# Second graph's target scores spread by TensorE into PSUM, score weights by one matmul, second x in one transfer, and a new order of the calls

## The diff under test

The second graph's four rows of target scores are made by TensorE into four PSUM banks, as the first graph's are, and ScalarE makes all of its `side` arrays. Those banks are shared with the sums, so calls of TensorE wait for the sides to have been read. The score columns come from one matmul of the transposed weight, which is loaded beside the weight. The mean's factor 1/N moves into ScalarE's copy. The second graph's x is one transfer; the bias rows come later in the queue. The calls of all engines are put in a new order.

```diff
-        side_far = sb("side_far", [P, T, N], fp8)
-        dst_far = [h1t[far][:], aht[far][:], atht[far][:], x3[far][:].rearrange("p t f -> p (t f)")]
-        dst_ps_of = (bank(0, 0), bank(0, 3), bank(0, 0), bank(far, 0))
+        dst_ps_of = ((bank(0, 0), bank(0, 3), bank(0, 0), bank(far, 0)),
+                     (bank(far, 1), bank(far, 2), bank(far, 0), bank(far, 3)))
+        score_ps = bank(far, B_TOP)[:, 0:2 * HEADS]
...
 @ block.sync
-            def spread_dst():
-                sync.wait_ge(sd_ok, nth(far))
-                sync.dma_start(dst_dram.rearrange("h p t -> p h t"), sd[far][:, 1, :, :]).then_inc(s_dst_out, 16)
-                sync.wait_ge(s_dst_out, 16)
-                for h in range(HEADS):
-                    sync.dma_start(dst_far[h], dst_dram[h].rearrange("p t -> (p t)").partition_broadcast(P)).then_inc(s_dst[h], 16)
-            load_x(0, 0)
-            sync.dma_start(w0c[:, 0:F], w0).then_inc(s_heads_in, 16)
-            load_x(1, 0)
-            load_x(1, 1)
+            sync.dma_start(x_in[0][:, cut_of(0), :], x[0, :, cut_of(0), :]).then_inc(s_x[0][0], 16)
+            sync.dma_start(x_in[1][:], x[1]).then_inc(s_x[1][0], 16)
+            sync.dma_start(edge_in[:], edges_in).then_inc(s_edges_in, 16)
             load_adj_t(0)
-            sync.dma_start(edge_in[:], edges_in).then_inc(s_edges_in, 16)
             sync.dma_start(last_sb[:], last_in).then_inc(s_last_in, 16)
             load_adj_t(1)
+            sync.dma_start(rows_sb[:].rearrange("p a f -> p (a f)"), rows.partition_broadcast(P)).then_inc(s_rows_in, 16)
             load_adj(0)
+            load_adj(1)
             sync.dma_start(w1_sb[:], w1_nodes).then_inc(s_w1, 16)
             sync.dma_start(b1_sb[:], b1).then_inc(s_b1_in, 16)
-            spread_dst()
-            load_adj(1)
...
 @ block.gpsimd, order of the calls
             deviation(0, 0, 1)
-            head_products()
-            head_means()
             deviation(0, 1, 0)
             deviation(0, 1, 1)
-            own_blocks(0)
+            low_values(0, 0)
+            low_values(0, 1)
             edge_parts(0)
-            add_bias(0)
-            low_values(0, 0)
             edge_parts(1)
-            low_values(0, 1)
-            laplace_weights()
-            edge_parts(2)
-            own_blocks(1)
             hi_values(1, 0)
             low_values(1, 0)
             rest_of_values(1, 0)
             hi_values(1, 1)
             low_values(1, 1)
+            rest_of_values(1, 1)
+            add_bias(0)
+            edge_parts(2)
             edge_parts(3)
-            rest_of_values(1, 1)
-            add_bias(1)
             rows_without_edges(0, 0)
             rows_without_edges(0, 1)
             bias_with_edges()
-            centered_weights()
             deviation(1, 0, 0)
             deviation(1, 0, 1)
+            add_bias(1)
             add_b1(0)
             rows_without_edges(1, 0)
+            degree_sums(0)
             rows_without_edges(1, 1)
-            degree_sums(0)
+            degrees(0)
+            node_scales(0)
             deviation(1, 1, 0)
             deviation(1, 1, 1)
-            degrees(0)
+            laplace_weights()
+            centered_weights()
             degree_sums(1)
...
             conv_scale(0, 0)
+            own_blocks(0)
...
             conv_bias(1)
+            own_blocks(1)
...
 @ block.scalar
-            act.dma_start(rows_sb[:].rearrange("p a f -> p (a f)"), rows.partition_broadcast(P)).then_inc(s_heads_in, 16)
+            act.dma_start(heads_sb[:], heads).then_inc(s_heads_in, 16)
+            def score_weights():
+                act.wait_ge(s_wa_ps, 1)
+                A.mul(score_w[:, 0:HEADS], score_ps[:, 0:HEADS], -1.0)
+                A.copy(score_w[:, HEADS:2 * HEADS], score_ps[:, HEADS:2 * HEADS]).then_inc(s_w0, 1)
             def sides(g, h, k):
                 act.wait_ge(sd_ok, nth(g))
-                if g == far:
-                    act.wait_ge(s_dst[h], 16)
-                    scores = dst_far[h].rearrange("p (n t) -> p t n", t=T)
-                else:
-                    act.wait_ge(dst_ps, h + 1)
-                    scores = dst_ps_of[h].rearrange("p (t n) -> p t n", t=T)
+                act.wait_ge(dst_ps[g][h], 1)
+                scores = dst_ps_of[g][h].rearrange("p (t n) -> p t n", t=T)
...
 @ block.vector
-            def far_sides(t):
-                dve.wait_ge(s_dst[FAR_HEAD], 16)
-                dve.wait_ge(sd_ok, nth(far))
-                V.tensor_scalar(side_far[:, t, :].rearrange("p (t n) -> p t n", t=T),
-                                dst_far[FAR_HEAD].rearrange("p (n t) -> p t n", t=T),
-                                sd[far][:, 0, FAR_HEAD, t:t + 1], None, ALU.is_gt, saturate=False).then_inc(side_far_ok, 1)
-            head_weights()
             scores(0)
             low_scores(0)
+            apply0(1, 0)
             apply0(1, 1)
...
             head(0, 3)
-            far_sides(0)
-            far_sides(1)
-            far_sides(2)
...
-            far_sides(3)
...
 @ block.tensor
+            def score_weights():
+                pe.wait_ge(s_heads_in, 16)
+                mm(score_ps, w0_t, score_w, start=True, stop=True).then_inc(s_wa_ps, 1)
             def project(g):
                 if g == 0:
                     pe.wait_ge(s_w0, 1)
-                    pe.wait_ge(s_w0_mean, 1)
-            def dst_rows(h):
+            def dst_rows(g, h):
...
+                elif g == far and h < 2:
+                    pe.wait_ge(hv_ok, nth(far))
+                elif (g, h) == (far, 2):
+                    pe.wait_ge(side_ok, HEADS)
+                elif (g, h) == (far, 3):
+                    pe.wait_ge(top_ok, nth(far))
                 for t in range(T):
-                    last = tr(dst_ps_of[h][:, t * P:(t + 1) * P], sd[0][:, 1, h, t:t + 1].broadcast_to([P, P]), ident[:])
+                    last = tr(dst_ps_of[g][h][:, t * P:(t + 1) * P], sd[g][:, 1, h, t:t + 1].broadcast_to([P, P]), ident[:])
             def no_edges(g, q):
+                pe.wait_ge(hv_ok, nth(g))
+                if g == far:
+                    pe.wait_ge(side_ok, nth(far, 2 * (q + 1), HEADS))
...
             warm_up(8)
+            score_weights()
             h0_transposed(0, 0)
             h0_transposed(0, 1)
             project(0)
+            top_rows(0)
+            dst_rows(0, 0)
             edge_rows()
-            dst_rows(0)
-            top_rows(0)
             h0_transposed(1, 0)
             h0_transposed(1, 1)
+            dst_rows(0, 1)
+            project(1)
             norm_rows()
...
             no_edges(0, 0)
+            dst_rows(1, 0)
             head(0, 0)
+            dst_rows(1, 1)
+            dst_rows(1, 3)
             head(0, 1)
             no_edges(0, 1)
             head(0, 2)
             head(0, 3)
+            dst_rows(1, 2)
             no_edges(1, 0)
-            no_edges(1, 1)
             head(1, 0)
             head(1, 1)
+            no_edges(1, 1)
             head(1, 2)
+            h1_transposed(0)
             head(1, 3)
-            h1_transposed(0)
             product_ah(0)
```

More of the change, by code:

```diff
@@ L44 @@
 MARK = -2.0
-FAR_HEAD = HEADS - 2
 ACT_SET = "natural_log_exp_and_others"
 COLS = F + 2 * HEADS
-ROW_SRC, ROW_DST, ROW_BIAS, ROW_B2 = range(4)
+ROW_BIAS, ROW_B2 = range(2)
 PIECES = ((0, (0, 1), 2), (0, (2, 3), 3), (1, (0, 1), 2), (1, (2,), 3), (1, (3,), 0))
@@ L73, in cut_of, with graph_kernel @@
     return slice(h * HALF, (h + 1) * HALF)
-def graph_kernel(nc, x, adj, adj_t, mask, rows, w0, w1_nodes, edges_in, b1, last_in, out):
+def graph_kernel(nc, x, adj, adj_t, mask, rows, heads, w1_nodes, edges_in, b1, last_in, out):
     ctx = ExitStack()
@@ L92, in graph_kernel @@
         shift_c = sb("shift_c", [P, 1])
[L93 to L97, removed]
+        rows_sb = sb("rows_sb", [P, 2, F])
+        heads_sb = sb("heads_sb", [P, COLS + F])
+        w0c, score_w, w0_t = heads_sb[:, 0:COLS], heads_sb[:, F:COLS], heads_sb[:, COLS:COLS + F]
         w1_sb = sb("w1_sb", [P, RELS, F])
@@ L215, in side_no @@
         def side_no(g, h):
-            return HEADS * g + h - int(g == far and h > FAR_HEAD)
+            return HEADS * g + h
         def sums_of(g, q, a):
@@ L232, in graph_kernel @@
         B_H2T, B_LIN, B_CONV, B_GLT, B_LAP = 0, 2, 0, 2, 0
-        dst_ps_of = (bank(0, 0), bank(0, 3), bank(0, 0), bank(far, 0))
+        dst_ps_of = ((bank(0, 0), bank(0, 3), bank(0, 0), bank(far, 0)),
+                     (bank(far, 1), bank(far, 2), bank(far, 0), bank(far, 3)))
+        score_ps = bank(far, B_TOP)[:, 0:2 * HEADS]
         norm_ps = bank(far, B_TOP)[0:2, 0:2 * F]
-        s_x = [[sem(f"s_x{g}{h}") for h in range(HALVES)] for g in range(GRAPHS)]
+        s_x = [[sem("s_x00"), sem("s_x01")], [sem("s_x1")] * HALVES]
         s_adj = [sem(f"s_adj{g}") for g in range(GRAPHS)]
         s_adj_t = [sem(f"s_adj_t{g}") for g in range(GRAPHS)]
-        s_heads_in, s_edges_in, s_w1, s_b1_in, s_last_in, s_mask = (
```

(140 more changed lines are left out.)

26 lines of the change are left out of this document (6 added, 20 removed).

## The program it belongs to

```python
def _L0_gnn_ref(x, adj, W, a_src, a_dst, bias):
    h = jnp.einsum('bnd,dhf->bnhf', x, W)            # 16 graphs, 512 nodes, 4 heads of 32
    e_src = jnp.einsum('bnhf,hf->bhn', h, a_src)
    e_dst = jnp.einsum('bnhf,hf->bhn', h, a_dst)
    e = jax.nn.leaky_relu(e_dst[:, :, :, None] + e_src[:, :, None, :], 0.2)
    attn = jax.nn.softmax(jnp.where((adj > 0.5)[:, None], e, -1e9), axis=-1)
    return jnp.einsum('bhij,bjhf->bihf', attn, h).reshape(b, n, 128) + bias
x = x + _L0_gnn_ref(relu(layernorm(x)), adj, ...)    # attention
x = x + _L1_gnn_ref(relu(layernorm(x)), adj, adj, ...)  # max over 7 relations: A, A, shift, their transposes, eye
x = x + _L2_gnn_ref(relu(layernorm(x)), adj, nodemask, ...)  # degree-normalised convolution
x = x + _L3_gnn_ref(relu(layernorm(x)), adj, ...)    # Laplacian layer, softplus
```

## Baseline

| | before |
|---|---|
| device time, three runs | 111.05, 110.39, 112.29 us (median 111.05) |
| span of the profiled execution, slowest core | 108.9 us |
| spans of the eight cores | 106.4 to 108.9 us |
| busy PE / DVE / ACT / POOL | 87.6 / 84.1 / 55.2 / 66.3 us |
| DMA moved | 8.04 MB |

### Its profile

How to read it: one execution, slowest core, us unless ns; L and a number is a source line. 1 busy time by engine, 2 the same in 40 slices (tenths; PEclk the granted TensorE clock), 3 DMA queues, 4 the chain that set the end, 5 groups by cost and what they waited for, 6 DMA issues and landing times.

```text
span 108.9 us, 2591 instructions; the slowest of 8 cores (106.4 to 108.9 us)
## 1 busy us (share of the span) xinstructions
PE 87.6 (80%) x932; PEld 66.9 (61%) x932; DVE 84.1 (77%) x261; ACT 55.2 (51%) x122; POOL 66.3 (61%) x114
## 2 busy tenths in 40 slices
PE   2950799776974765666998999999999999999950
PEld 1220777675964755665443566557677989799950
DVE  4643666999979999999999004943999999897781
ACT  3011029875869996999968330002010342537681
POOL 3224864995999269947589999493033044728820
PEclk9999999999999999999999999999999999999999
DMA  3989998411998310000000000000000000000023
GB/s 74 125 198 288 322 328 305 188 13 11 87 341 331 81 39 11 0 6 0 0 0 0 0 0 0 3 6 0 0 0 0 0 0 0 6 0 0 0 96 96
DMA packets 4200, 8.04 MB, mean 74 GB/s; under 512 B 1110, under 2 KB 2653, under 8 KB 3677
## 3 DMA queue, kind: packets, MB, share of 16 engines
q1 hardware_dynamic: 3901, 7.50, 23.5%
q10 hardware_dynamic: 288, 0.39, 2.5%
HBM read 7.35 MB, written 0.54 MB: 73 GB/s over the span
## 4 chain that ended last, share of the span: by engine, by line
PE 37%; DVE 19%; POOL 16%; issue 12%; DMA 10%; ACT 3%; SPq 2%; POOLq 0%; DVEq 0%
DMA adj_tr<-in_adj_t 10%; PE ps L1453 5%; PE ps L1428 5%; PE ps L1403 5%; PE ps L1442 3%; PE ps L1400 3%; PE ps L1401 3%; PE ps L1376 3%; PE ps L1383 3%; POOL adj_own L460 3%; POOL val L401 3%; POOL rstd L375 3%; DVE att L1007 2%; DVE side_far L955 2%; DVE x L1014 2%
## 5 line engine op out<-in xcount | busy, mean ns | idle before, releaser
L375 POOL TENSOR_TENSOR rstd<-ve,half_neg 128x2 f32<-128x2 f32 x16 | 11.9, 761 | 13.1 <-DVE ve L884 12.8
L1344 PE MATMUL ps<-val,late 128*128 128x66 bf16 x128 | 12.8, 193 | 6.8 <-DVE late L969 6.0
L1344 PEld LDWEIGHTS ps<-val,late 128*128 128x128 fp8e4 x128 | 11.8, 96 | 7.7 <-DVE late L969 6.9
L1026 DVE TENSOR_REDUCE hv<-ps 128x128 f32<-128x896 f32 x8 | 8.7, 1083 | 10.1 <-PE ps L1404 10.0
L1344 PE MATMUL ps<-rest,late 128*128 128x66 bf16 x128 | 12.7, 193 | 0.0
L1344 PE MATMUL ps<-part_lo,late 128*128 128x66 bf16 x128 | 12.7, 193 | 0.0
L1344 PEld LDWEIGHTS ps<-part_lo,late 128*128 128x128 fp8e4 x128 | 12.0, 97 | 0.0
L1344 PEld LDWEIGHTS ps<-rest,late 128*128 128x128 fp8e4 x128 | 11.9, 96 | 0.0
L688 ACT ACTIVATE side<-ps,sd 128x512 fp8e4<-128x512 f32 x16 | 9.9, 684 | 1.8 <-PE ps L1314 1.1
L727 ACT COPY h0t<-ps 128x256 f32<-128x256 f32 x4 | 1.5, 372 | 13.7 <-PE ps L1411 13.7
L1453 PE MATMUL ps<-rest,adj_tr 128*128 128x128 f32 x64 | 7.7, 278 | 0.4 <-DVE rest L1058 0.4
(11 more groups left out here) (166 smaller groups left out, 285.6 us busy)
## 6 DMA issues: line engine op xcount, KB each, us to landing
adj_tr<-in_adj_t SPq DMA_DIRECT2D x2, 1024.0 KB, 10.8
adj_in<-in_adj SPq DMA_DIRECT2D x2, 1024.0 KB, 11.1
w_sb<-in_w_nodes SPq DMA_DIRECT2D x1, 448.0 KB, 13.3
x_in<-in_x SPq DMA_DIRECT2D x3, 128.0 KB, 8.0
out_y<-late SPq DMA_DIRECT2D x3, 128.0 KB, 1.7
rows_sb<-in_rows ACTq DMA_DIRECT2D x1, 256.0 KB, 3.0
b_sb<-in_b SPq DMA_DIRECT2D x1, 256.0 KB, 13.2
h1t<-dst_dram SPq DMA_DIRECT2D x1, 256.0 KB, 7.2
```

The source lines that it names most:

```text
L375: G.tensor_tensor(rstd[n][g][:, cut], ve[n][g][:, cut], half_neg[:, cut], ALU.pow).then_inc(pow_ok[n], 1)
L1026: V.tensor_reduce(best[g][:, k, :], banks(g, B_REL[k], 2).rearrange("p a n -> p (a n)")[:, 0:RELS * F] .rearrange("p (r f) -> p f r", f=F) ...
L1344: last = mm(bank(g, B_HEADS[q][i // 2])[:, o:o + VAL], pos[g][h][:, t, i * P:(i + 1) * P], parts[g][n][:, t, h, :], start=False, stop=(i % ...
```

## Expected

VectorE, with ScalarE close behind, was taken to bound the kernel until about 60 us, then gapless TensorE. Savings of 5.1 plus 2 us, less new costs, net 5.5 us: 105.5 us predicted, range 101.8 to 109.8.

## On the chip

The kernel now needs 6.5% more time.

| | before | after |
|---|---|---|
| device time, median of 4 runs | 110.97 us | 117.59 us (117.32 to 118.69) |
| ratio, 95% interval | | 1.065 (1.059 to 1.072): slower |
| span of the profiled execution, slowest core (core 3 in both) | 108.9 us | 115.8 us (its own time 117.81 us) |
| spans of the eight cores | 106.4 to 108.9 us | 111.2 to 115.8 us |
| busy PE / DVE / ACT / POOL | 87.6 / 84.1 / 55.2 / 66.3 us | 95.2 / 80.6 / 51.1 / 63.2 us |

The account below looks back on a forecast made before the run.

Parts of the forecast that it names:

- VectorE sheds 5.1 us, and sides read from PSUM are faster: Second graph's first layer: VectorE loses 5.1 us of `side_far`; ScalarE's sixteen sides take some 10.9 us, replacing twelve at 14.6 us.
- The front gives about 2 us: First projection no longer waits 3.9 us for GpSimd's mean weights; other waits eat about half, so 2 us gained.
- VectorE stalls about 1.5 us: Last head's product stands behind the first graph's transposes, `edge` product waits for all sides: VectorE stalls about 1.5 us.
- Net 5.5 us off the point where TensorE's closed stretch begins: TensorE's gapless stretch, from 60 us on, begins 5.5 us sooner: 5.1 plus 2, less what is new.
- That stretch stays 23 us without a gap, its work being the same.: TensorE from 60 us on: the closed stretch keeps its 23 us without a gap, as its work is the same.
- GpSimd's own blocks will fit in the stretch: GpSimd's own blocks move into TensorE's closed stretch, where GpSimd was busy 13.4 of 23 us, and are expected to fit.
- The way to the other side: Shared PSUM banks chain engines tighter, GpSimd's postponed work comes late: gain lost and more, 114 us; chance of over 2% slower 0.09.

## Looking back

### Why the prediction was wrong

The change took 117.59 us in place of 110.97 (ratio 1.065); the forecast was 105.5 us, with 101.8 to 109.8 as its range. The main cause is the place of two calls in ScalarE's program, a part of the diff that its shortened form ahead leaves out:

```diff
 @ block.scalar, order of the calls
 row_sums(0)
 column_sums(0)
-row_sums(1)
-product_ah(0)
 h1_transposed(0)
-column_sums(1)
+product_ah(0)
 product_ath(0)
+row_sums(1)
+column_sums(1)
```

The second graph's row and column sums, 5.2 us of work that needs only the loaded adjacency, were put behind three copies that wait for TensorE, and the first relation product needs the sums. With those two calls put back ahead of the product copies in the changed kernel it took 113.28 us, 3.8 us less than the 117.1 us at which it stands on that chip by its ratio. With ScalarE's calls in the late order in the kernel before, and nothing else changed, that kernel took 114.73 in place of 109.96 us, 4.8 us more. With TensorE's product for the second graph's last head put back ahead of the first graph's transposes, the changed kernel took 113.66 us, 3.4 us less; that brings the three copies forward and the sums behind them by 2.8 us, so it mends in good part the same wait.

- **VectorE sheds 5.1 us, and sides read from PSUM are faster.** Right. VectorE makes no sides any more, and a side of the second graph takes 0.71 us in place of 1.20 to 1.24. TensorE's waits for `pos` fell from 6.0 to 0.5 us. The Trainium skill gives a reason for the slow ones (SBUF — State Buffer, "Door 1: The DMA port swizzle"): SBUF is read in lines of 16 bytes, and an access that crosses into a new line pays. The old reads had a stride of four fp32, 16 bytes; the trace agrees in direction (1.20 to 1.24 against 0.71 us), but the change alters stride and memory at once, so it does not tell the two apart.
- **The front gives about 2 us.** Mis-sized, to the good: the first scores are copied at 11.10 us in place of 14.25, 3.15 us sooner.
- **VectorE stalls about 1.5 us, as the last head's product stands behind the first graph's transposes.** Right in kind; the wait was 2.0 us.
- **Net 5.5 us off the point where TensorE's closed stretch begins.** Mis-sized: the second graph was ready 1.4 us sooner. Besides that stall, TensorE idled 2.2 us for the first graph's values ahead of that head, and the granted clock was 0.64 in the 4.7 us behind the hole. GpSimd now did the first graph's degree sums ahead of the second graph's last rows, and its powers (2.5 us) and scales ahead of the second graph's deviations. With the calls of ScalarE, TensorE and GpSimd put back in this region the second graph was ready 3.9 us sooner, with no stall for the last head, so that is what the rest of the change gave there in place of 5.5.
- **"That stretch stays 23 us without a gap, its work being the same."** This is the step that failed. The same work does not mean the same time: the stretch was closed only because each of its inputs was early. The prediction named GpSimd's blocks, degrees and weights as what might come late, for the deviations and the convolution; it did not name ScalarE's sums, which the first relation needs, though their calls had moved. From the second graph being ready to the first relation product it took 7.2 us in place of 3.7, as TensorE idled 3.2 us for the sums (`sum_cols`, into which GpSimd turns them); then the idle TensorE was granted only half its clock, which cost 2.8 us on the slowest core, 1.2 to 1.4 us on four others and nothing there on three; then the first convolution product came 1.6 us late, because GpSimd's addition of the bias stood behind a power that had waited for VectorE, and behind the convolution's scales. -1.4 + 3.6 + 2.8 + 1.6, and 0.3 of small shifts, are the 6.9 us by which the span grew. With 14 matmuls in the hole that nobody reads, the relations ran at full clock from the start on all cores; the kernel took 116.11 us, 1.0 us less than 117.1, which is within the uncertainty.
- **GpSimd's own blocks will fit in the stretch.** Right: they stayed there in the kernel with the three orders put back, where TensorE was busy 23.4 of 23.6 us up to the convolution.
- **The way to the other side: shared banks, and GpSimd late, 114 us.** The direction was that of the result, its first reason was not the cause. TensorE did wait 1.9 us for sides before it could reuse their banks, but it did so too with banks, spreads and transfers as changed and only the three orders put back, and that kernel took 107.55 us, 2.7% less than the one before (110.32). GpSimd's order alone, put back around the end of the attention, gave 1.3 us (116.23 against 117.5 us), and the 1.6 us ahead of the convolution were gone with it.

All the rest of the change is thus worth some 3 us, not 5.5, and the three moves around the end of the attention (ScalarE's sums, TensorE's last head, GpSimd's order) cost about 10 together. What stays open is how these 10 us split: put back one at a time they gave 3.8, 3.4 and 1.3 us, and in each such kernel TensorE still idled for what the other two held up. Single calls inside GpSimd's moves were not tried one by one, and neither was the new order of VectorE's calls, nor the new order of the others ahead of that region; all these are in the kernel of 107.55 us.

### What to carry to other kernels

When a diff reorders calls, follow each input of the stretch that bounds the kernel back to its engine's program, and look at what it now stands behind. A call that needs nothing but loaded data belongs ahead of those that wait for another engine, in the idle time there. A hole in a busy TensorE can cost more than its length, since the work behind it may run at the lower clock (here 3.2 us of idle time, and up to 2.8 us behind it); and a gain in one stage is lost if the next one's inputs were only just in time.

### What the runs showed of the hardware

The same idle times cost different cores differently. In the changed kernel three cores (0, 2 and 4) fell to the lower clock one step sooner, while they waited for the second graph: its product with the adjacency took 5.30 us in place of 3.60, which filled the hole ahead of the sums, and the relations ran at full clock. Four lost 1.2 to 1.4 us in the relations, core 3 lost 2.8 us. So the price of a gap is read from all cores, not from one.

VectorE's work can take far longer while GpSimd is adding beside it. Two scalings that take 0.28 us each at their fastest took 2.51 us together, just as long as two additions of GpSimd beside them (VectorE first, then GpSimd, after):

```profile
44.81 2.51 DVE L974 TENSOR_SCALAR h<-h,rstd 128x128 f32<-128x128 f32 x2 [0.20 <-POOL rstd L357]
```

```profile
44.75 1.26 POOL L375 TENSOR_TENSOR xb<-x_in,rows_sb 128x512 f32<-128x512 f32 x1
45.98 1.26 POOL L477 TENSOR_TENSOR xe<-x,b_sb 128x512 f32<-128x512 f32 x1
```

The Trainium skill (SBUF — State Buffer, "Who interferes with whom") names an exclusive lock on the port pair that the two engines share. The times fit it, but no run here took GpSimd's additions away, so it is argued and not shown. In the kernel before, one addition of GpSimd falls beside the same scalings, and one of them takes 1.26 us:

```profile
49.38 2.00 DVE L1021 TENSOR_SCALAR h<-h,rstd 128x128 f32<-128x128 f32 x4
```

```profile
49.84 1.26 POOL L508 TENSOR_TENSOR xe<-x,b_sb 128x512 f32<-128x512 f32 x1
```

The change's order puts the second addition, `xb`, there as well. TensorE, which waits for these scalings, then idled 2.2 us in place of 0.9; the last head's move has a part in that too, as with it undone the wait was 1.4 us. `xb` stayed in its new place in the kernel of 107.55 us, so what it costs is open.
